# A split held back, transposes dealt out anew behind the loop, and one wait less in step 1

## The chip, the cores and the metric

The kernel runs on one core of a Trainium2 chip. The metric is the device time of one execution in microseconds (us); the time before is the median of three executions. The core's engines are TensorE (PE, matmuls; its weight loads are listed as PEld), VectorE (DVE), ScalarE (ACT), GpSimd (POOL) and SyncE (SP), which here only issues DMAs. Each engine works through its own list of instructions in order; between engines there are semaphores: an instruction adds to one when it is done, and another engine waits for a count before it goes on.

## What is computed

The reference, cut to what matters, on 8 blocks of 128 tokens with 512 features:

```python
x = layernorm(x + delays(x))          # by autocorrelation (FFT): rows shifted by the best 6 lags, softmax-weighted
# cross attention: 32 heads of 128, keys and values from ctx, a bias per head, a mask
h   = rmsnorm(x) ;  q, k, v = h @ w_q.T, ctx @ w_k.T, ctx @ w_v.T
p   = softmax(where(mask, q @ k.T + bias, -inf))
x   = layernorm(x + (x + (p @ v) @ w_out.T))
# feed forward: 512 -> 1024 -> 512, and a routed part through 256 latent features
h   = relu(x @ up_w) ** 2 @ down_w
r   = ((x @ fc1_w) @ expert_w) * sum(top2(x @ gate_w)) @ fc2_w
x   = layernorm(x + layernorm(h + r) * gamma + beta)
```

All is in float32. A product is made of three matmuls: each operand is split into a rounded high part and the low rest (`_hi`, `_lo`), and hi*lo, lo*hi and hi*hi are summed in PSUM (`mm3`, L1848 to L1852).

## The kernel before, in words

A long first stage (to about 373 us) makes the autocorrelation part, the first layernorm and all keys and values, which go to DRAM. Then comes the attention, 16 pairs of heads with 4 steps each, 64 steps in all (`units`). Step n is head j % 2 of pair g on half j // 2 of the tokens (4 blocks), n = 4g + j. Behind these steps comes the feed forward part in two halves of 4 blocks.

All orders are written out by hand, one list for each engine. PE's list for a step is in `pair_pe` (L2077): `project(n + 2)` makes the queries two steps ahead, `turn_probs(n)` transposes the probabilities of step n on PE (L2016), `outputs(n - 3)` multiplies two blocks of attended values by the output weights, `attend(n)` multiplies probabilities by values (L1856, L1857), `scores(n + 2)` multiplies queries by keys (also L1856, L1857). In the first pair the outputs are missing and the queries are made one step further ahead: the order there is `project(2)`, `scores(1)`, `turn_probs(0)`, `project(3)`, `attend(0)`, `scores(2)`, `turn_probs(1)`, `attend(1)`, `scores(3)`, `project(4)`, `turn_probs(2)`, `attend(2)`.

`project(n)` writes PSUM bank 0 (`psQ`), except that the first three write banks 4, 5 and 1 (`q_bank` says where ACT finds them). Before it writes, it waits until the queries of the projection before it have been split (`s_q_lo`, counted by DVE). `project(3)` waits as well for the last sum of the key and value stage (`s_c[C12]`), which read bank 0.

What the other engines do in a step: ACT copies the high part of keys, values, queries (`mix<-psum`) and turned probabilities (`pt<-psum`), and makes the exponentials. DVE makes the low part of the turned probabilities and of the queries (L1394), adds bias and mask to the scores (`softmax_in`, L1485), takes the minimum (L1492), sums the attended values (L1509, L1514), scales the exponentials (`softmax_out`, L1499 to L1503), and adds the outputs to the rows in `acc` (`add_out`, L1519). POOL makes the low parts of keys and values (L711) and bias and mask (`bias_and_mask`, L764).

Behind the loop the order around the change is this. The rows of a block are complete when the last `add_out` of it is done. DVE then takes its mean and variance (`y_stats`, L1678, L1680), POOL raises the variance to the power -1/2 (`y_power`, L896 and L898), DVE norms the rows in place (`x2`, L1684, counted by `s_x2_ready`), PE transposes them into bank 2 or 3 (`x2_transposes`, L2115), ACT copies the high part (`x2_hi`) and DVE makes the low part (`x2_lo`). Of the first half the blocks are 0 to 3; blocks 4 to 7 get their last outputs (of steps 62 and 63) in the same stretch. These products are cut up: `outputs(o, g, first_tile, which, heads)` makes those of the blocks in `which` and of the heads in `heads`, 3 matmuls for each pair of them. The second head's (heads = (1,)) need the attended values of step 63, which DVE completes late (`s_a_lo`). `fuse` multiplies the expert weights by the weights of fc2, 12 matmuls; it needs POOL's low part of fc2 (`split_low(FC2)`, L886). Then `up(0, 0)`, the first product of the feed forward part, needs the low parts of all four blocks (`s_x2_lo`) and waits until all outputs have been added (`s_o_add`), since it writes a bank that held outputs.

POOL's list behind the loop (L940 to L954) is `y_power(0)`, `y_power(1)`, `split_low(FC2)`, `y_power(2)`, `y_power(3)`, then, when four blocks are normed, the low parts of three pieces of the weights of the second layer (`DOWN`), then beta and the later blocks.

Of the kernel before, what the change touches and what calls it, by code (L numbers as in the profile page):

```python
# [24 lines left out]
PAIRS = H // 2  # L25
# [3 lines left out]
LC = LAT // P  # L29
# [25 lines left out]
def build(nc, t):  # L55
    units = 4 * PAIRS
    with ExitStack() as ctx:
# [3 lines left out]
        def sem(name):  # L61
            return ctx.enter_context(nc.semaphore(name))
# [31 lines left out]
        wo = [mix[:, (2 * i + 1) * PIECE:(2 * i + 2) * PIECE].rearrange("p (a n) -> p a n", a=2) for i in (0, 1)]  # L94
# [30 lines left out]
        banks = [psum[:, i] for i in range(8)]  # L125
# [20 lines left out]
        def out_banks(o):  # L146
            return LATE.get(o, psO) if isinstance(o, int) else psO
# [67 lines left out]
        s_q_lo = sem("q_lo")  # L215
# [10 lines left out]
        s_a_lo = sem("a_lo")  # L226
# [10 lines left out]
        s_o_add = sem("o_add")  # L237
# [9 lines left out]
        s_x2_ready = sem("x2_ready")  # L247
# [7 lines left out]
        s_fused_mm = sem("fused_mm")  # L255
# [186 lines left out]
        UP, FC1, EXPERT, FC2, DOWN = (0, 1, 2, 3), 4, 5, 6, (7, 8, 9, 10)  # L442
        BY_VECTOR = (10,)
        expert_turned = [wvq[i][:, PIECE:PIECE + LC * LAT].rearrange("p (c n) -> p c n", c=LC) for i in (0, 1)]
# [40 lines left out]
        def ffn_src(k):  # L485
            return raw[:, ffn_slot(k), 0:LC * LAT if k == EXPERT else PIECE]

        def low_done(k):

            if k in BY_VECTOR:  # L490
                return s_f_lo, BY_VECTOR.index(k) + 1
            return s_fp_lo, k + 1 - len([b for b in BY_VECTOR if b < k])
# [13 lines left out]
        def tile_cols(tile):  # L506
            return slice(tile * P, (tile + 1) * P)
# [188 lines left out]
        def _(pool):  # L696
# [187 lines left out]
            def split_low(k):  # L884
                pool.wait_ge(s_f_hi, k + 1)
                nc.gpsimd.tensor_tensor(ffn_dst(1, k), ffn_src(k), ffn_dst(0, k), ALU.subtract  # L886
                                        ).then_inc(s_fp_lo, 1)
# [5 lines left out]
            def power(s_out, var, mid, dst):  # L893

                g = nc.gpsimd
                g.tensor_scalar(mid, var, EPS, None, ALU.add).then_inc(s_var_eps, 1)  # L896
                pool.wait_ge(s_var_eps, next(powers))
                g.tensor_tensor(dst, mid, half_pow[:, :], ALU.pow).then_inc(s_out, 1)  # L898
# [5 lines left out]
            def y_power(tile):  # L904
                pool.wait_ge(s_y_stats_b, tile + 1)
                power(s_rstd, mv[:, tile, 1:2], stat[:, tile, 0:1], stat[:, tile, 1:2])
# [32 lines left out]

            y_power(0)  # L940
            y_power(1)
            split_low(FC2)
            y_power(2)
            y_power(3)
# [445 lines left out]
        def _(dve):  # L1390
# [125 lines left out]
            def add_out(o, i, tile):  # L1516

                dve.wait_ge(s_o_mm, 2 * o + i + 1)
                v.tensor_tensor(acc[:, tile, :], out_banks(o)[i][:, :], acc[:, tile, :], ALU.add).then_inc(s_o_add, 1)  # L1519
# [209 lines left out]
            def x2_lo(tile):  # L1729
                dve.wait_ge(s_x2_hi, tile + 1)  # L1730
                lo_part(xn[1][:, :, tile_cols(tile)], banks[2 + tile % 2][:, :].rearrange("p (c n) -> p c n", c=DC),
                        xn[0][:, :, tile_cols(tile)]).then_inc(s_x2_lo, 1)
# [61 lines left out]
            x2_lo(1)  # L1794
            x2(2)
            x2(3)
            for i in range(2):
                add_out(units - 2, i, 4 + i)
            x2_lo(2)
            x2_lo(3)  # L1800
            for i in range(2):
                add_out(units - 1, i, 6 + i)
# [42 lines left out]
        def _(pe):  # L1845
            mm = nc.tensor.matmul

            def mm3(out, lhs, rhs, first, last):  # L1848

                mm(out, lhs(0), rhs(1), start=first, stop=False)  # L1850
                mm(out, lhs(1), rhs(0), start=False, stop=False)  # L1851
                return mm(out, lhs(0), rhs(0), start=False, stop=last)  # L1852
# [125 lines left out]
            def project(n, g, j, out):  # L1978

                hp, hf = j % 2, j // 2  # L1980
                if isinstance(g, int):
                    pe.wait_ge(s_wq_lo, 2 * g + hp + 1)
                else:
                    pe.wait_ge(s_wq_lo, 2 * g + (hp + 1))
                if isinstance(n, int) and n < 3:
                    if n == 2:
                        pe.wait_ge(s_tu4, GROUPS - 1)
                    else:
                        pe.wait_ge(s_xt_lo, B)
                else:  # L1990
                    if isinstance(n, int) and n == 3:
                        pe.wait_ge(s_c[C12], GROUPS)
                    pe.wait_ge(s_q_lo, n)
                for c in range(DC):
                    last = mm3(out[:, :], lambda i: wq[i][:, hp, c, :],
                               lambda i: xn[i][:, c, hf * HALF:(hf + 1) * HALF], c == 0, c == DC - 1)
                last.then_inc(s_q_mm, 1)
# [33 lines left out]
            def outputs(o, g, first_tile, which=range(2), heads=range(2)):  # L2031

                hf = first_tile // HB
                pe.wait_ge(s_wo_lo, g + 1)
                if due(4 * g + 2 * hf + heads[-1] + 1):
                    pe.wait_ge(s_a_lo, 4 * g + 2 * hf + heads[-1] + 1)
                for i in which:
                    lt = slice(((first_tile + i) % HB) * P, ((first_tile + i) % HB + 1) * P)

                    if isinstance(o, int) and o in LATE:  # L2040
                        pe.wait_ge(s_q_lo, units)
                        pe.wait_ge(s_scores_full, 4 * units)
                        pe.wait_ge(s_o_add, 2 * (o - 2) + i + 1)
                    elif not isinstance(o, int) or due(2 * o + i - 1):
                        pe.wait_ge(s_o_add, 2 * o + (i - 1))
                    for hp in heads:
                        last = mm3(out_banks(o)[i][:, :], lambda i_: at[i_][:, hf, hp, lt], lambda i_: wo_of(g)[i_][:, hp, :],
                                   hp == 0, hp == 1)
                    if heads[-1] == 1:
                        last.then_inc(s_o_mm, 1)  # L2050
# [52 lines left out]
            def x2_transposes(tile):  # L2103
                pe.wait_ge(s_x2_ready, tile + 1)
                if tile == 0:
                    pe.wait_ge(s_t_lo, units)
                    pe.wait_ge(s_o_add, 2 * (units - 4))
                elif tile == HB:
                    pe.wait_ge(s_lg_copied, 1)
                elif tile == HB + 1:  # L2110
                    pe.wait_ge(s_route, HB)
                elif tile > 1:
                    pe.wait_ge(s_x2_lo, tile - 1)
                for c in range(DC):
                    last = nc.tensor.transpose(banks[2 + tile % 2][:, c * P:(c + 1) * P],  # L2115
                                               acc[:, tile, c * P:(c + 1) * P], ident[:, :])
                last.then_inc(s_x2_mm, 1)
# [11 lines left out]

            def up(hf, o):  # L2130
                n = IC * hf + o
                if n == 0:
                    pe.wait_ge(s_q_lo, units)
                    pe.wait_ge(s_o_add, 2 * units)
                    pe.wait_ge(s_x2_lo, HB)
                    for k in UP:
                        pe.wait_ge(*low_done(k))
                if due(n - 1):
                    pe.wait_ge(s_up_lo, n - 1)
                for c in range(DC):  # L2140
                    last = mm3(banks[o % 2][:, :], lambda i: cx[i][:, c, tile_cols(o)],
                               lambda i: xn[i][:, c, half_cols(hf)], c == 0, c == DC - 1)
                last.then_inc(s_up_mm, 1)

            def fuse():
                pe.wait_ge(*low_done(EXPERT))
                pe.wait_ge(*low_done(FC2))
                pe.wait_ge(s_a_lo, units)
                for o in range(LC):
                    for c in range(LC):  # L2150
                        last = mm3(banks[4 + o][:, :], lambda i: expert_turned[i][:, c, tile_cols(o)],
                                   lambda i: wo[i][:, c, :], c == 0, c == LC - 1)
                    last.then_inc(s_fused_mm, 1)

            def logits(hf):

# [65 lines left out]
            outputs(units - 2, PAIRS - 1, 4, (0, 1), (0,))  # L2222
            x2_transposes(0)
            outputs(units - 1, PAIRS - 1, 6, (0,), (0,))
            x2_transposes(1)
            outputs(units - 2, PAIRS - 1, 4, (0, 1), (1,))
            outputs(units - 1, PAIRS - 1, 6, (0,), (1,))
            x2_transposes(2)
            outputs(units - 1, PAIRS - 1, 6, (1,))
            x2_transposes(3)  # L2230
            fuse()
            for hf in range(2):
                up(hf, 0)
                x_latent(hf)
# [84 lines left out]
```

## Time and profile before

| | us |
|---|---|
| median of three executions (1015.55 to 1016.0) | 1015.81 |
| the profiled execution, its own time | 1014.95 |
| its span, first to last instruction | 1013.1 |
| PE busy | 987.2 (97%) |
| DVE busy | 714.5 (71%) |
| POOL busy | 555.0 (55%) |
| ACT busy | 517.7 (51%) |

Times of the trace count from the first instruction. A row of a timeline has the start, the duration, the engine, the line of the kernel, the operation, what is written from what, and in brackets the idle time of the engine ahead of it, with what ended it. A matmul's duration covers its way through the array, so the next one starts before it ends; the time from start to start is what PE pays.

### The profile page before, as it was taken

To read this page: it belongs to the slowest core of one execution; us is meant where nothing else is said; L and a number is where in the kernel's file an instruction comes from. 1 tells how busy PE (TensorE), PEld (TensorE's weight loads), DVE (VectorE), ACT (ScalarE), POOL (GpSimd) and SP (SyncE) were. 2 spreads that over 40 slices of the span, in tenths; PEclk is the share of its full clock that TensorE was granted. 3 is DMA by queue.
4 is the path that set the end of the run, shared out by engine and by line. 5 is a ranking of instruction groups with operands and counts; after the bars stand their busy time and mean duration, and the time that the engine had idled before them with its cause. 6 is when DMAs were issued, how large, how long until landed. Compare 5 with 4: busy or idle time off the path is not lost.

```text
span 1013.1 us, 18530 instructions
## 1 busy us (share of the span) xinstructions
PE 987.2 (97%) x5652; PEld 859.6 (85%) x5652; DVE 714.5 (71%) x1710; ACT 517.7 (51%) x1276; POOL 555.0 (55%) x505
## 2 busy tenths in 40 slices
PE   8999999999999997999999999999999999899996
PEld 7888788899999986888888888888888888678785
DVE  5768676576556646978787878787888788842526
ACT  6755444442222236666666566666666666444260
POOL 0345867555345436856765666666656665851113
PEclk9999999999999998999999999999999999999998
DMA  7543444454444346333332333422343323300011
GB/s 270 176 157 125 157 156 161 152 212 143 167 167 158 123 133 210 96 108 107 106 121 86 98 106 109 127 88 94 101 125 110 98 78 105 115 1 1 1 42 41
DMA packets 57585, 119.81 MB, mean 118 GB/s; under 512 B 7232, under 2 KB 11328, under 8 KB 57536
## 3 DMA queue, kind: packets, MB, share of 16 engines
q1 hardware_dynamic: 57536, 119.19, 35.0%
q8 instruction: 27, 0.44, 0.2%
q14 instruction: 22, 0.18, 0.1%
HBM read 83.51 MB, written 35.65 MB: 118 GB/s over the span
## 4 chain that ended last, share of the span: by engine, by line
PE 74%; DVE 3%; POOL 1%; ACT 0%; issue 0%; POOLq 0%; DVEq 0%; ACTq 0%
PE psum L1850 20%; PE psum L1852 20%; PE psum L1851 20%; PE psum L1856 8%; PE psum L1857 3%; PE psum L2016 3%; POOL stat L918 0%; POOL wvq_lo L886 0%; DVE st L1760 0%; DVE smx L1758 0%; DVE acc L1684 0%; DVE pt L1394 0%; POOL cx_lo L886 0%; DVE xn_lo L1394 0%; DVE acc L1777 0%
## 5 line engine op out<-in xcount | busy, mean ns | idle before, releaser
L711 POOL TENSOR_TENSOR mix<-kf,mix 128x512 fp32r<-128x512 f32 x64 | 83.1, 1298 | 162.7 <-ACT mix L970 161.8
L1850 PE MATMUL psum<-mix,av_hi 128*128 128x256 f32 (+1 forms) x496 | 171.8, 346 | 0.0
L1850 PE MATMUL psum<-xn_lo,ext_hi 128*128 128x512 f32 x256 | 104.7, 409 | 3.0 <-DVE mix L1394 3.0
L1852 PE MATMUL psum<-xn_hi,ext_hi 128*128 128x512 f32 x256 | 100.9, 394 | 0.0
L1850 PEld LDWEIGHTS psum<-mix,av_hi 128*128 128x128 f32 x496 | 94.3, 190 | 7.5
L1851 PE MATMUL psum<-xn_hi,ext_lo 128*128 128x512 f32 x256 | 100.5, 393 | 0.0
L1184 ACT ACTIVATE smx<-smx,nmin 128x128 f32<-128x128 f32 x256 | 99.2, 394 | 2.2 <-DVE nmin L1492 2.2
L1852 PE MATMUL psum<-mix,av_hi 128*128 128x512 f32 x240 | 94.3, 393 | 0.0
L1851 PE MATMUL psum<-mix,av_lo 128*128 128x512 f32 x240 | 93.8, 391 | 0.0
L970 ACT ACTIVATE mix<-psum 128x512 fp32r<-128x512 f32 x70 | 41.7, 597 | 89.9 <-PE psum L1852 87.1
L1394 DVE TENSOR_TENSOR pt<-psum,pt 128x512 fp32r<-128x512 f32 x66 | 45.6, 691 | 59.4 <-ACT pt L970 59.4
L1519 DVE TENSOR_TENSOR acc<-psum,acc 128x512 f32<-128x512 f32 x128 | 87.0, 681 | 0.0
L711 POOL TENSOR_TENSOR av_lo<-wvq_hi,av_hi 128x512 fp32r<-128x512 f32 x64 | 83.0, 1298 | 0.7 <-ACT av_hi L970 0.7
L764 POOL TENSOR_TENSOR smx<-far,bias 128x512 f32<-128x512 f32 x64 | 83.2, 1299 | 0.3 <-DMA v_blocks<-smx 0.3
L970 ACT ACTIVATE mix<-raw 128x256 fp32r<-128x256 f32 (+1 forms) x93 | 49.9, 540 | 57.9 <-PE psum L1852 51.8
L970 ACT ACTIVATE av_hi<-psum 128x512 fp32r<-128x512 f32 x74 | 43.9, 593 | 68.9 <-PE psum L1857 68.6
L1856 PE MATMUL psum<-pt,av_hi 128*128 128x256 f32 x256 | 63.4, 325 | 5.0 <-DVE pt L1394 4.6
L1485 DVE TENSOR_TENSOR smx<-psum,smx 128x512 f32<-128x512 f32 x64 | 44.2, 691 | 33.8 <-PE psum L1857 32.9
L789 POOL TENSOR_TENSOR mix<-raw,mix 128x256 fp32r<-128x256 f32 x45 | 34.5, 767 | 58.3 <-ACT mix L970 58.1
L1856 PE MATMUL psum<-mix 128*128 128x256 f32 x256 | 66.4, 336 | 0.0
L1080 ACT ACTIVATE smx<-psum 128x512 f32<-128x512 f32 x31 | 18.3, 590 | 92.7 <-PE psum L1852 92.7
L1394 DVE TENSOR_TENSOR mix<-psum,mix 128x512 fp32r<-128x512 f32 x70 | 47.6, 681 | 17.1 <-ACT mix L970 17.1
(274 smaller groups left out, 3172.4 us busy)
## 6 DMA issues: line engine op xcount, KB each, us to landing
kf<-k_blocks SPq DMA_DIRECT2D x64, 256.0 KB, 2.7
wvq_hi<-v_blocks SPq DMA_DIRECT2D x64, 256.0 KB, 2.9
raw<-in_wk SPq DMA_DIRECT2D x16, 512.0 KB, 3.6
k_blocks<-far SPq DMA_DIRECT2D x32, 256.0 KB, 2.3
raw<-in_wv SPq DMA_DIRECT2D x16, 512.0 KB, 4.5
v_blocks<-rows SPq DMA_DIRECT2D x32, 256.0 KB, 2.2
raw<-in_wq SPq DMA_DIRECT2D x16, 512.0 KB, 3.2
raw<-in_wo SPq DMA_DIRECT2D x16, 512.0 KB, 3.3
```

The source lines that it names most:

```text
L711: g.tensor_tensor(dst_lo, src, dst_hi, ALU.subtract).then_inc(s_lo, 1)
L764: nc.gpsimd.tensor_tensor(bm, far[:, HB * hf:HB * hf + HB, :], g_, ALU.subtract).then_inc(s_bm_ready, 1)
L789: g.tensor_tensor(weights_of(1, w, block), by_chunk_of(w, part(w, block)), weights_of(0, w, block), ALU.subtract).then_inc(s_ks_plo, 1)
L970: return a.activation(dst, src, ACT.Copy)
L1184: a.activation(soft[parity][:, b, :], soft[parity][:, b, :], ACT.Exp, bias=nmin[:, b:b + 1], scale=-1.0, accum_out=esum[:, 0, b:b + 1]).th ...
L1394: return v.tensor_tensor(dst, src, hi, ALU.subtract)
L1485: v.tensor_tensor(s, psS[:, :, 0], bm, ALU.add).then_inc(s_scores_sum, 1)
L1519: v.tensor_tensor(acc[:, tile, :], out_banks(o)[i][:, :], acc[:, tile, :], ALU.add).then_inc(s_o_add, 1)
L1850: mm(out, lhs(0), rhs(1), start=first, stop=False)
L1851: mm(out, lhs(1), rhs(0), start=False, stop=False)
L1852: return mm(out, lhs(0), rhs(0), start=False, stop=last)
L1856: mm(out, lhs(0), rhs_both, start=True, stop=False)
```

## The change

On POOL the split of fc2's weights waits until two blocks are normed. On PE the pieces behind the loop are put in another order, and `fuse` is cut into its two halves. On DVE the two additions of step 62 are put around `x2_lo(2)`. `up(0, 0)` waits for three fewer additions, `up(0, 1)` for two of those three; `down`, which is unchanged, waits for all as before. And `project(3)` no longer waits for the split of the queries of `project(2)`.

```diff
@@ POOL, behind the loop
             y_power(0)
             y_power(1)
+            pool.wait_ge(s_x2_ready, 2)
             split_low(FC2)
             y_power(2)
             y_power(3)
@@ DVE, behind the loop
             x2_lo(1)
             x2(2)
             x2(3)
-            for i in range(2):
-                add_out(units - 2, i, 4 + i)
+            add_out(units - 2, 0, 4)
             x2_lo(2)
+            add_out(units - 2, 1, 5)
             x2_lo(3)
@@ PE, project(n, ...)
                     if isinstance(n, int) and n == 3:
                         pe.wait_ge(s_c[C12], GROUPS)
-                    pe.wait_ge(s_q_lo, n)
+                    else:
+                        pe.wait_ge(s_q_lo, n)
@@ PE, up(hf, o)
+                if n == 1:
+                    pe.wait_ge(s_o_add, 2 * (units - 1) + 1)
                 if n == 0:
                     pe.wait_ge(s_q_lo, units)
-                    pe.wait_ge(s_o_add, 2 * units)
+                    pe.wait_ge(s_o_add, 2 * (units - 2) + 1)
@@ PE, fuse: one half of the columns in a call
-            def fuse():
-                pe.wait_ge(*low_done(EXPERT))
-                pe.wait_ge(*low_done(FC2))
-                pe.wait_ge(s_a_lo, units)
-                for o in range(LC):
+            def fuse(o):
+                if o == 0:
+                    (the three waits)
...
@@ PE, behind the loop
             outputs(units - 2, PAIRS - 1, 4, (0, 1), (0,))
             x2_transposes(0)
             outputs(units - 1, PAIRS - 1, 6, (0,), (0,))
+            outputs(units - 2, PAIRS - 1, 4, (0, 1), (1,))
             x2_transposes(1)
-            outputs(units - 2, PAIRS - 1, 4, (0, 1), (1,))
             outputs(units - 1, PAIRS - 1, 6, (0,), (1,))
+            outputs(units - 1, PAIRS - 1, 6, (1,))
             x2_transposes(2)
-            outputs(units - 1, PAIRS - 1, 6, (1,))
+            fuse(0)
             x2_transposes(3)
-            fuse()
+            fuse(1)
```

## Rows read from the trace of the kernel before

**Rows 1.** Waits of PE, whole run: who <- for whom: us in total, times, longest.

```profile
PE psum L1856 <- DVE pt L1394: 4.6, 2, 3.1
PE psum L1850 <- DVE mix L1394: 3.0, 1, 3.0
PE psum L2115 <- DVE acc L1684: 2.8, 2, 1.7
```

**Rows 2.** Timeline of PE, first steps of the loop.

```profile
376.86 0.66 PE L2016 MATMUL psum<-ident,smx 128*128 128x128 f32 x4
380.55 0.47 PE L1850 MATMUL psum<-xn_lo,ext_hi 128*128 128x512 f32 x1 [3.04 <-DVE mix L1394]
...
383.37 0.28 PE L1856 MATMUL psum<-pt,av_hi 128*128 128x256 f32 x1
...
385.17 0.62 PE L2016 MATMUL psum<-ident,smx 128*128 128x128 f32 x4
388.88 0.55 PE L1856 MATMUL psum<-pt,av_hi 128*128 128x256 f32 x1 [3.09 <-DVE pt L1394]
...
396.74 0.60 PE L2016 MATMUL psum<-ident,smx 128*128 128x128 f32 x4
398.81 0.39 PE L1856 MATMUL psum<-pt,av_hi 128*128 128x256 f32 x1 [1.47 <-DVE pt L1394]
```

**Rows 3.** Timeline of DVE, first steps of the loop.

```profile
379.73 0.68 DVE L1394 TENSOR_TENSOR mix<-psum,mix 128x512 fp32r<-128x512 f32 x1
...
381.92 1.52 DVE L1503 TENSOR_TENSOR smx<-smx,esum 128x512 f32<-128x512 f32 x1
385.37 0.69 DVE L1485 TENSOR_TENSOR smx<-psum,smx 128x512 f32<-128x512 f32 x1 [1.93 <-PE psum L1857]
```

**Rows 4.** Timeline of POOL, first steps of the loop.

```profile
381.59 1.30 POOL L764 TENSOR_TENSOR smx<-far,bias 128x512 f32<-128x512 f32 x1
```

**Rows 5.** By stretch: length, busy PE, PEld, DVE, ACT, POOL; granted clock; DMA.

```profile
388.00:390.00 2.00, 1.12 (x5) 1.12 (x6) 1.76 (x5) 1.60 (x9) 2.00 (x3) 0.73 0.50 190
390.00:392.00 2.00, 2.00 (x11) 2.00 (x10) 1.62 (x2) 0.60 (x1) 1.10 (x1) 0.50 0.41 88
...
396.00:398.00 2.00, 1.34 (x8) 0.89 (x7) 0.00 (x0) 1.06 (x3) 2.00 (x2) 1.00 0.66 224
```

**Rows 6.** The same view in short stretches, where the clock fell and rose.

```profile
388.90:389.00 0.10, 0.10 (x1) 0.10 (x1) 0.10 (x1) 0.10 (x1) 0.10 (x1) 0.69 0.76 287
...
395.70:395.80 0.10, 0.10 (x1) 0.05 (x1) 0.00 (x0) 0.00 (x0) 0.10 (x1) 0.68 0.37 20
```

**Rows 7.** Timeline of PE, behind the loop.

```profile
874.35 0.66 PE L2115 MATMUL psum<-ident,acc 128*128 128x128 f32 x4
874.76 0.47 PE L1850 MATMUL psum<-ext_lo,av_hi 128*128 128x512 f32 x1
...
877.39 0.66 PE L2115 MATMUL psum<-ident,acc 128*128 128x128 f32 x4 [1.70 <-DVE acc L1684]
...
881.23 0.66 PE L2115 MATMUL psum<-ident,acc 128*128 128x128 f32 x4 [1.09 <-DVE acc L1684]
...
883.46 0.48 PE L1850 MATMUL psum<-mix,wvq_hi 128*128 128x512 f32 x1
...
886.36 0.47 PE L1850 MATMUL psum<-xn_lo,cx_hi 128*128 128x512 f32 x1
```

**Rows 8.** Timeline of DVE, behind the loop.

```profile
868.26 1.34 DVE L1519 TENSOR_TENSOR acc<-psum,acc 128x512 f32<-128x512 f32 x2
...
873.75 0.55 DVE L1684 TENSOR_SCALAR acc<-acc,mv,stat 128x512 f32<-128x512 f32 x1 [0.75 <-POOL stat L898]
...
875.53 1.80 DVE L1684 TENSOR_SCALAR acc<-acc,mv,stat 128x512 f32<-128x512 f32 x1
...
877.86 0.68 DVE L1678 BATCH_NORM_STATS2 st<-acc 128x6 f32<-128x512 f32 x1
...
879.46 1.25 DVE L1394 TENSOR_TENSOR xn_lo<-psum,xn_hi 128x512 fp32r<-128x512 f32 x2
880.63 1.00 DVE L1684 TENSOR_SCALAR acc<-acc,mv,stat 128x512 f32<-128x512 f32 x2
...
884.37 0.69 DVE L1394 TENSOR_TENSOR xn_lo<-psum,xn_hi 128x512 fp32r<-128x512 f32 x1 [0.95 <-ACT xn_hi L970]
```

**Rows 9.** Timeline of POOL, behind the loop.

```profile
868.86 3.66 POOL L886 TENSOR_TENSOR wvq_lo<-raw,wvq_hi 128x1024 fp32r<-128x1024 f32 x2
...
873.99 0.73 POOL L898 TENSOR_TENSOR stat<-stat,half_pow 128x1 f32<-128x1 f32 x1
874.69 2.36 POOL L886 TENSOR_TENSOR mix<-raw,mix 128x1024 fp32r<-128x1024 f32 x1
878.84 0.22 POOL L896 TENSOR_SCALAR stat<-mv 128x1 f32<-128x1 f32 x1 [1.79 <-DVE mv L1680]
...
879.99 0.56 POOL L898 TENSOR_TENSOR stat<-stat,half_pow 128x1 f32<-128x1 f32 x1
881.71 2.41 POOL L886 TENSOR_TENSOR kf<-raw,kf 128x1024 fp32r<-128x1024 f32 x1 [1.16 <-DVE acc L1684]
```

**Rows 10.** Timeline of ACT, behind the loop.

```profile
883.74 0.60 ACT L970 ACTIVATE xn_hi<-psum 128x512 fp32r<-128x512 f32 x1 [1.22 <-PE psum L2115]
```

**Rows 11.** DVE's L1503: ns least/median/most, first and last start.

```profile
L1503 DVE TENSOR_TENSOR smx<-smx,esum x64: 691/692/2590, 376.1 to 865.7; 128x512 f32<-128x512 f32 x64
```

More of the change, by code:

```diff
@@ L2143, in up @@
                 last.then_inc(s_up_mm, 1)
-            def fuse():
-                pe.wait_ge(*low_done(EXPERT))
-                pe.wait_ge(*low_done(FC2))
-                pe.wait_ge(s_a_lo, units)
-                for o in range(LC):
[L2150 to L2153, printed above, removed]
+            def fuse(o):
+                if o == 0:
+                    pe.wait_ge(*low_done(EXPERT))
+                    pe.wait_ge(*low_done(FC2))
+                    pe.wait_ge(s_a_lo, units)
+                for c in range(LC):
+                    last = mm3(banks[4 + o][:, :], lambda i: expert_turned[i][:, c, tile_cols(o)],
+                               lambda i: wo[i][:, c, :], c == 0, c == LC - 1)
+                last.then_inc(s_fused_mm, 1)
             def logits(hf):
```

## The prediction

> **What bounds the kernel now.** I read the page first: PE is busy 97% of the span, so a change counts only where PE stands still or waits for its clock. The next view is the list of PE's waits [rows 1]. Three kinds carry nearly all of the idle time that this change can reach: two waits of attend for the low part of turned probabilities (4.6 us), one wait for the low part of queries (3.0), two waits of the block transposes for a normed block (2.8). The timelines say where they lie: the first two kinds in the first three steps of the loop [rows 2], the third behind the loop [rows 7]. Between them, over some 460 us, these rows put no wait, so what is won in the first steps is carried through the loop. The last view is the granted clock by stretch [rows 5, 6]: at 388.9 it falls to 0.50 (1.2 of 2.4 GHz), after PE had stood 3.04 and 3.09 us with 5 us of work between, and rises at 395.7, after 6.8 us.
>
> **Step 1: the wait dropped.** project(3) starts at 380.55, after 3.04 us idle, released by the low part of the queries of project(2), done at 379.73 + 0.68 = 380.41 [rows 2, 3]. Without that wait it starts when the four transposes of 376.86 are through. Four transposes cost 0.41 to the next start (874.35 to 874.76 [rows 7]), so 377.27. It takes 383.37 - 380.55 = 2.82: done at 380.09. attend(0) and scores(2) take 385.17 - 383.37 = 1.80: done at 381.89; the query part that scores(2) needs (380.41) is there in time.
>
> What is late next: the probabilities of step 1. DVE makes them until 381.92 + 1.52 = 383.44 whatever PE does [rows 3], so PE's next transposes start at 383.50 instead of 385.17. The following attend(1) hangs on DVE: its softmax addition at 385.37 waited 1.93 for scores(2) and now starts at 383.47 (DVE free at 383.44, the mask ready at 381.59 + 1.30 = 382.89 [rows 4]). From that addition to attend(1) it is 388.88 - 385.37 = 3.51, so attend(1) moves to 386.98: **1.90 us earlier**. Of the 3.04 taken away the rest becomes a new wait for the probabilities.
>
> Then the clock. From attend(1) to the next transposes it is 396.74 - 388.88 = 7.86 us, nearly all at half clock. At full clock the same work is 1.80 (attend, scores) + 2.82 (project) = 4.62, so the fall costs 3.24. After the change PE has between 381.89 and 386.98, 5.1 us, only four transposes: a thinner stretch than either before 388.9. So I take it that the clock falls again. If all 6.8 us at half clock lie on work, the cost is again 3.24 and the gain stays 1.90; if it falls while PE still stands, say 1.5 us before 386.98, it costs 0.75 less: 2.65. I take 2.3. The ends for this step are 1.90 + 3.24 = 5.14 (the clock stays up) and, if the executions that were timed before did not have the fall and those after do, 2.3 - 3.24 = -0.9.
>
> **Behind the loop.** Up to the first product of step 63 (874.76 [rows 7]) nothing changes. These 3 matmuls end at 875.5 (12 matmuls of fuse take 886.36 - 883.46 = 2.90, so 0.24 each). Then come six products of the second head, ahead of the transposes of block 1. They need the attended values of step 63, which DVE finishes as it turns to the norm of block 1, about 875.62 [rows 8]; so 875.68 to 877.14. Meanwhile block 1 is normed. Before, this took 1.80 (875.53 to 877.33) beside POOL's split of fc2 (874.69 to 877.05); the norm of block 0 took 0.55 [rows 8, 9]. With the split held, it ends at 876.1. Transposes of block 1 at 877.14 to 877.55, no wait (1.70 gone), then the last nine products, 2.2: 879.7.
>
> DVE goes on from 876.1: one addition (0.60, half of the pair at 868.26 less its overlap), two sets of statistics (879.46 - 877.86 = 1.60) to 878.3, two low parts (880.63 - 879.46 = 1.17) to 879.47. POOL splits fc2 from 876.15 to 878.55. The two powers are queued behind it: they took 878.84 to 880.55, so 0.86 each, now done at 879.4 and 880.26. So block 2 is normed at 879.5 to 880.0, block 3 at 880.3 to 880.8. Here POOL's queue, with the held split, is as late as DVE, and costs block 3 about 0.3. PE: transposes of block 2 at 880.05 (0.35 idle, where 1.09 was); first half of fuse 880.46 to 881.91 (the split it needs was done at 878.55, 1.9 us of cover); transposes of block 3 to 882.32; second half to 883.77. The low part of block 3 follows its transposes: four take 0.66 to the result (882.57), ACT's copy 0.60, DVE's part 0.69, with three hand-overs of 0.03 (884.34 to 884.37 [rows 8, 10]): 883.95. DVE's two split additions fit around it: 880.8 to 882.6. up(0, 0) starts at 883.95, where it was 886.36: **2.4 us earlier**. The additions of step 63 (two, 1.28) now fall under up's 12 matmuls; up(0, 1), behind x_latent too, finds them done. The splits of the second layer's weights start at 880.85 instead of 881.71 [rows 9]. Whatever follows hangs on PE and moves along.
>
> Do additions and statistics suffer beside the moved split? The pair at 868.26 took 1.34, partly beside the split of 868.86 [rows 8, 9]: no. From below: if the norm of block 1 still takes until 877.33, the rest follows as before with the powers at 880.7 and 881.5, and up starts at 885.1: 1.2.
>
> One rule speaks against this part. The Trainium skill's "SBUF — State Buffer", section "Who interferes with whom", says that DVE in its two-port modes and GpSimd exclude each other for a whole instruction, whoever starts first. By it the norm of block 2, at 879.5, starts under POOL's second power (879.4 to 880.26) and would be held to 880.26. The rows say otherwise for a power: the norm of block 0 took 0.55 at 873.75 under the power of 873.99, which itself took 0.73 where the later one took 0.56 [rows 8, 9]. By the rule the transposes of block 2 start 0.7 later and the gain behind the loop is 1.7; by the rows 2.4. I go by the rows.
>
> **Sum.** 2.3 + 2.4 = 4.7 us. The profiled execution took 1014.95 (span 1013.1), so 1010.25 of its kind; the median of the timed runs is 0.86 above it, so 1011.1.
>
> **Rivals.**
> - The clock stays up. For it: PE's two idle pieces are 1.6 and 3.1 us, not longer than before. Against it: only transposes lie between. 5.14 + 2.4 = 7.54: 1008.3. Chance 0.17.
> - POOL's second power (to 880.26) holds the norm of block 2, so that its transposes and all behind them come 0.7 later: 2.3 + 1.7 = 4.0: 1011.8. Against: the norm of block 0 [rows 8, 9]. Chance 0.10. This is what the State Buffer page's rule, above, would make of it.
> - The norm of block 1 was not slow because of POOL. For it: it is one row. Against: DVE's L1503 shows the same pattern, 1.52 (ending at 383.44) beside POOL's 381.59 to 382.89, where the median is 0.69 [rows 3, 4, 11]. 2.3 + 1.2 = 3.5: 1012.3. Chance 0.06.
> - The dropped wait isn't what holds project(3); another count is late too, and step 1 gains nothing. Against: the row names the queries' low part and starts 0.14 after it. 2.4: 1013.4. Chance 0.04.
> - The fall of the clock is new in the timed runs: -0.9 + 2.4 = 1.5: 1014.3, no measurable change. For it: it is seen in one execution only. Chance 0.07.
> - Slower: the clock falls at 386.98 and PE, thinly fed in these steps (1.47 idle at 398.81 too), doesn't get it back for long. Half of the closed time is lost; it outweighs 7.54 once the clock is down for 15.1 us, beyond 402.1; up to 412 it is 12.5 - 7.54 = 5.0 slower: 1020.8. Against: before, 6.8 us of half-speed work raised it [rows 6]. Chance 0.04.
>
> **How the numbers follow.** The forecast has 0.52. A measurement of this kernel tells some 0.2% (2 us) from no change. Faster: all but the last two rivals and some of the fourth, 0.87; within 0.2%: 0.08; slower 0.05. The range holds the bounds of step 1 and of the part behind the loop: from the clock that stays up (1008.3, less 0.5 for the runs' spread) to step 1 or the norm failing alone (1013.4): 1007.8 to 1013.4.
>
> **What would show it.** Right: PE's row for project(3) directly behind the transposes, without idle; a new wait of 1.6 us before the next transposes, for DVE's L1503; attend(1) 1.9 earlier; the norm of block 1 at 0.55; no wait at the transposes of block 1, and under 0.5 at those of block 2; up(0, 0) 2.4 earlier against the loop's end. Wrong: the granted clock at 1.00 through 385 to 396, or at 0.50 for longer than 6.8 us; a norm of block 2 or 3 over 0.8; a wait inside the loop that wasn't there.

## The result and the profile after

| | before | after |
|---|---|---|
| median beside each other, 5 executions of each | 1015.81 us | 1009.57 us |
| the profiled execution, its own time | 1014.95 | 1009.37 |
| its span | 1013.1 | 1007.5 |
| PE busy | 987.2 | 985.2 |

The ratio is 0.9949, interval 0.9936 to 0.9962: 5.2 us faster (3.9 to 6.5); the two medians lie 6.2 apart, the two profiled spans 5.6. The forecast was 1011.1 in a range of 1007.8 to 1013.4. In the file of after a line stands one or two higher than in before: the transposes behind the loop are L2117, DVE's norm is L1685, its scaling of the probabilities L1504.

PE's waits, whole run (who <- for whom: us in total, times, longest); they answer to [rows 1]:

```profile
PE psum L1857 <- DVE pt L1395: 5.5, 2, 4.0
...
PE psum L1851 <- DVE mix L1395: 0.7, 1, 0.7
PE psum L2018 <- DVE smx L1504: 0.6, 2, 0.4
...
PE psum L2117 <- DVE acc L1685: 0.2, 1, 0.2
```

The wait of project(3) for queries, 3.0, is gone (the 0.7 of the same form lies at 7.7 us, in the first stage), and the waits for normed blocks fell from 2.8 to 0.2. The waits of attend grew from 4.6 to 5.5: a part of what was taken away came back there. Where these lie, PE's timeline shows; it answers to [rows 2] down to 395.58, then to [rows 7]:

```profile
376.72 0.66 PE L2018 MATMUL psum<-ident,smx 128*128 128x128 f32 x4 [0.41 <-DVE smx L1504]
377.13 0.48 PE L1851 MATMUL psum<-xn_lo,ext_hi 128*128 128x512 f32 x1
...
379.97 0.28 PE L1857 MATMUL psum<-pt,av_hi 128*128 128x256 f32 x1
...
382.16 0.65 PE L2018 MATMUL psum<-ident,smx 128*128 128x128 f32 x4 [0.24 <-DVE smx L1504]
386.84 0.58 PE L1857 MATMUL psum<-pt,av_hi 128*128 128x256 f32 x1 [4.02 <-DVE pt L1395]
...
393.51 0.60 PE L2018 MATMUL psum<-ident,smx 128*128 128x128 f32 x4
395.58 0.39 PE L1857 MATMUL psum<-pt,av_hi 128*128 128x256 f32 x1 [1.47 <-DVE pt L1395]
...
871.11 0.66 PE L2117 MATMUL psum<-ident,acc 128*128 128x128 f32 x4
...
873.94 0.60 PE L2117 MATMUL psum<-ident,acc 128*128 128x128 f32 x4
...
876.79 0.66 PE L2117 MATMUL psum<-ident,acc 128*128 128x128 f32 x4 [0.16 <-DVE acc L1685]
...
878.67 0.60 PE L2117 MATMUL psum<-ident,acc 128*128 128x128 f32 x4
...
880.84 0.47 PE L1851 MATMUL psum<-xn_lo,cx_hi 128*128 128x512 f32 x1 [0.17 <-issue]
```

project(3) stands at 377.13, right behind its transposes. From the first transposes to attend(1) it is now 10.12 us (386.84 - 376.72), where it was 12.02: 1.90 less. Behind the loop the transposes of block 1 have no wait (1.70 before) and those of block 2 one of 0.16 (1.09 before); from the transposes of block 0 to up(0, 0) it is 9.73, where it was 12.01: 2.28 less.

The 5.6 us of the span lie so: 0.14 before the first transposes (376.86 to 376.72); 3.10 from there to the transposes of block 0, all of it in the first three steps but 0.01 (attend(2) moved by 3.23, the transposes of block 0 by 3.24); 2.28 behind the loop; 0.1 behind up(0, 0).

DVE's timeline, first steps and behind the loop, answers to [rows 3, 8]:

```profile
380.14 0.20 DVE L1500 TENSOR_SCALAR esum<-esum 128x4 f32<-128x4 f32 x1 [0.25 <-ACT smx L1185]
...
380.59 1.51 DVE L1504 TENSOR_TENSOR smx<-smx,esum 128x512 f32<-128x512 f32 x1
383.33 0.69 DVE L1486 TENSOR_TENSOR smx<-psum,smx 128x512 f32<-128x512 f32 x1 [1.22 <-POOL smx L764]
...
872.29 0.54 DVE L1685 TENSOR_SCALAR acc<-acc,mv,stat 128x512 f32<-128x512 f32 x1
...
876.18 0.55 DVE L1685 TENSOR_SCALAR acc<-acc,mv,stat 128x512 f32<-128x512 f32 x1
877.18 0.55 DVE L1685 TENSOR_SCALAR acc<-acc,mv,stat 128x512 f32<-128x512 f32 x1 [0.45 <-POOL stat L898]
...
879.93 0.69 DVE L1395 TENSOR_TENSOR xn_lo<-psum,xn_hi 128x512 fp32r<-128x512 f32 x1 [0.41 <-ACT xn_hi L971]
880.54 1.28 DVE L1520 TENSOR_TENSOR acc<-psum,acc 128x512 f32<-128x512 f32 x2
```

And POOL's, beside it, to [rows 4, 9]:

```profile
380.28 1.28 POOL L711 TENSOR_TENSOR av_lo<-wvq_hi,av_hi 128x512 fp32r<-128x512 f32 x1
381.52 1.72 POOL L764 TENSOR_TENSOR smx<-far,bias 128x512 f32<-128x512 f32 x1
...
872.91 2.41 POOL L886 TENSOR_TENSOR mix<-raw,mix 128x1024 fp32r<-128x1024 f32 x1 [1.44 <-DVE acc L1685]
...
875.58 0.57 POOL L898 TENSOR_TENSOR stat<-stat,half_pow 128x1 f32<-128x1 f32 x1
876.13 0.22 POOL L896 TENSOR_SCALAR stat<-mv 128x1 f32<-128x1 f32 x1
876.43 0.72 POOL L898 TENSOR_TENSOR stat<-stat,half_pow 128x1 f32<-128x1 f32 x1
877.81 2.39 POOL L886 TENSOR_TENSOR kf<-raw,kf 128x1024 fp32r<-128x1024 f32 x1 [0.66 <-DVE acc L1685]
```

The split of fc2 waits 1.44 and starts at 872.91, when the norm of block 1 (872.29 + 0.54) is through; that norm takes 0.54 instead of 1.80. In the first steps DVE and POOL hold each other up: DVE's scaling of the probabilities took 1.51 beside POOL's L711 (median 0.69 in [rows 11]), and POOL's mask, ready to start at 381.52, took 1.72 beside the rest of the scaling (1.30 in [rows 4]). So DVE's next addition waited 1.22 for the mask.

The clock, by stretch (length, busy PE, PEld, DVE, ACT, POOL; granted clock; DMA), answers to [rows 5]:

```profile
384.00:386.00 2.00, 0.00 (x0) 0.00 (x0) 1.97 (x11) 1.04 (x4) 2.00 (x3) 0.58 1.03 404
386.00:388.00 2.00, 1.16 (x5) 1.16 (x6) 2.00 (x4) 1.27 (x8) 2.00 (x2) 0.50 1.03 383
388.00:390.00 2.00, 2.00 (x11) 2.00 (x11) 1.05 (x3) 0.60 (x1) 0.16 (x1) 0.50 0.91 265
390.00:392.00 2.00, 2.00 (x9) 1.74 (x9) 1.41 (x3) 1.39 (x3) 0.68 (x1) 0.72 0.12 45
392.00:394.00 2.00, 2.00 (x12) 1.53 (x10) 1.41 (x9) 0.58 (x2) 2.00 (x3) 1.00 0.18 15
```

and to [rows 6], where it fell and rose:

```profile
384.30:384.40 0.10, 0.00 (x0) 0.00 (x0) 0.10 (x1) 0.10 (x1) 0.10 (x1) 0.51 1.29 492
...
391.10:391.20 0.10, 0.10 (x1) 0.08 (x1) 0.10 (x1) 0.10 (x2) 0.00 (x0) 0.86 0.00 0
```

It is down (0.50, 1.2 GHz) for 6.8 us again, from 384.3 to 391.1, but 2.5 of these lie on the wait of PE that ends at 386.84, and only 4.3 on work. Before, nearly all lay on work. From attend(1) to the next transposes it is 6.67, where it was 7.86 and would be 4.62 at full clock.

### The profile page after: what moved, and what is told of

Read it like the earlier page. It is cut to its first block, busy times and chain, and to the rows that moved or that the text cites. A ratio compares the mean times of both kernels' runs of the same rounds, so it can differ in the third digit from the quotient of the medians.

```text
span 1007.5 us, 18531 instructions
## 1 busy us (share of the span) xinstructions
PE 985.2 (98%) x5652; PEld 858.4 (85%) x5652; DVE 712.7 (71%) x1710; ACT 517.9 (51%) x1276; POOL 555.2 (55%) x505
## 4 chain that ended last, share of the span: by engine, by line
PE 73%; DVE 3%; POOL 2%; ACT 0%; issue 0%; DMA 0%; POOLq 0%; DVEq 0%
PE psum L1851 20%; PE psum L1853 19%; PE psum L1852 19%; PE psum L1857 8%; PE psum L1858 3%; PE psum L2018 3%; POOL av_lo L711 0%; POOL stat L918 0%; POOL wvq_lo L886 0%; POOL smx L764 0%; DVE st L1761 0%; DVE smx L1759 0%; DMA v_blocks<-smx 0%; POOL cx_lo L886 0%; DVE xn_lo L1395 0%
## 5 line engine op out<-in xcount | busy, mean ns | idle before, releaser
L711 POOL TENSOR_TENSOR mix<-kf,mix 128x512 fp32r<-128x512 f32 x64 | 83.0, 1297 | 160.1 <-ACT mix L971 160.1
L711 POOL TENSOR_TENSOR av_lo<-wvq_hi,av_hi 128x512 fp32r<-128x512 f32 x64 | 83.0, 1297 | 1.1 <-ACT av_hi L971 1.1
```

Of the source, the lines that this page charges most:

```text
L711: g.tensor_tensor(dst_lo, src, dst_hi, ALU.subtract).then_inc(s_lo, 1)
```

## The experiments

The theory: the change is two independent gains. In step 1 PE no longer waits for queries, and what of that is kept depends on where the fall of the clock lies. Behind the loop the held split takes POOL out of the way of one norm, and the new order gives PE work while norms are made. Times below are behind the first transposes (F, 376.72 in after) and behind the transposes of block 0 (T, 871.11), so that executions can be laid over each other. Of a kernel that was executed once, these positions count, not its time. With the whole change behind the loop, up(0, 0) stood 9.73 to 9.74 behind T in four executions, and 9.95 in a fifth.

**Each half alone.** Before, with the wait of step 1 dropped and nothing else:

```diff
                     if isinstance(n, int) and n == 3:
                         pe.wait_ge(s_c[C12], GROUPS)
-                    pe.wait_ge(s_q_lo, n)
+                    else:
+                        pe.wait_ge(s_q_lo, n)
```

> The kernel before, with the dropped wait of project(3) alone. Theory (the two parts are independent and add up): in the loop's first steps all is as in the changed kernel (no idle before project(3), attend(1) 2.0 and attend(2) 3.1 us earlier than before), the loop keeps it, and behind the loop the old waits of 1.7 and 1.1 us stand, with up(0, 0) 12.0 us after the transposes of block 0. Time 3.1 below before: 1012.7. Rival (the first steps' gain past 1.9 us is only where the clock happened to fall in one execution): 1.9 below, 1013.9, with the clock down for more than 4.3 us of PE's work.

Measured: 1011.6 us, ratio 0.9969 (0.9957 to 0.9982). attend(1) starts 10.13 behind F, T comes 495.13 behind F (497.49 before, 494.39 after); up(0, 0) is 12.02 behind T, as before. The time is 3.1 lower, as expected, but in the profiled execution attend(2) came only 2.35 earlier against F, not 3.1: there the clock fell at 386.2, and 5.8 us of its fall lay on work, as the rival said of the clock.

After, with that wait put back:

```diff
-                    else:
-                        pe.wait_ge(s_q_lo, n)
+                    pe.wait_ge(s_q_lo, n)
```

> The changed kernel with the wait of project(3) put back. Theory: 3.0 us idle before project(3), the clock down from about 388.9 to 395.7 as before, attend(2) at about 398.8; behind the loop up(0, 0) 9.7 us after the transposes of block 0, as in the changed kernel. Time 2.3 below before: 1013.5. Rival (the part behind the loop gains only because the loop ends earlier against the weight transfers): up(0, 0) again 11 to 12 us after the transposes, 1015.8.

Measured: 1013.5, ratio 0.9984 (0.9975 to 0.9993). up(0, 0) is 9.73 behind T, as after. The two ratios multiply to 0.9953, against 0.9949 for both: the halves add up. In its profiled execution the clock fell twice in the first steps, which was not expected: from 378.8, while PE stood for 2.81 us ahead of project(3), to 385.6, and again from 392.4 to 395.8. T came 498.46 behind F, 1.0 later than in the trace of before.

**The hold.** After, without the hold of POOL:

```diff
             y_power(1)
-            pool.wait_ge(s_x2_ready, 2)
             split_low(FC2)
```

> The changed kernel without the hold of fc2's split. Theory (POOL's split blocks the norm of block 1, and DVE's delay runs through to block 3): the norm of block 1 takes 1.8 us again, ending with the split; the transposes of block 1 still don't wait (six products lie ahead of them), those of block 2 wait over 1 us; up(0, 0) 10.7 to 10.9 after the transposes of block 0 instead of 9.7; time 1.1 above the changed kernel, 1010.7. Rival 1 (the new order alone covers it, the hold is worth nothing): up at 9.7, 1009.6. Rival 2 (the norm of block 1 was slow for another reason): it takes 0.55 without the hold too.

Measured: 1011.27, ratio 0.9966 (0.9952 to 0.9979); up(0, 0) 10.95 behind T. DVE's row for the norm of block 1:

```profile
873.02 1.82 DVE L1684 TENSOR_SCALAR acc<-acc,mv,stat 128x512 f32<-128x512 f32 x1
```

and POOL's for the split, back in its old place:

```profile
872.18 2.38 POOL L886 TENSOR_TENSOR mix<-raw,mix 128x1024 fp32r<-128x1024 f32 x1
```

The norm ends at 874.84, the split at 874.56: the norm is done a little after the split, as in [rows 8, 9]. So the 1.80 of before was POOL's doing, and holding the split is what makes it 0.54. The transposes of block 2 wait 1.10 again.

The hold alone, in before:

```diff
             y_power(1)
+            pool.wait_ge(s_x2_ready, 2)
             split_low(FC2)
```

> The kernel before with the hold of fc2's split alone, old order on PE. Theory (the hold frees the norm of block 1, and what then sets the end is block 2, normed 5.65 us after the transposes of block 0): the norm of block 1 0.55; transposes of block 1 1.8 us after those of block 0 (3.04 before), of block 2 5.7 after (6.9 before) with a wait of 1.2; up(0, 0) 10.8 after (12.0 before). Rival (the hold only moves POOL's work onto the powers, which then hold block 2): transposes of block 2 6.9 after, up 12.0.

Measured in one execution: 1014.81, with two falls of the clock in the first steps (379.4 to 386.2 and 393.0 to 396.5). PE's rows for the transposes of block 0 and for up(0, 0), and DVE's for the norm of block 1:

```profile
875.48 0.66 PE L2116 MATMUL psum<-ident,acc 128*128 128x128 f32 x4
...
886.29 0.47 PE L1851 MATMUL psum<-xn_lo,cx_hi 128*128 128x512 f32 x1
```

```profile
876.67 0.54 DVE L1685 TENSOR_SCALAR acc<-acc,mv,stat 128x512 f32<-128x512 f32 x1
```

The norm takes 0.54, its transposes still wait 0.43, those of block 2 1.16, and up(0, 0) is 10.81 behind T. The hold alone gives 1.2, everything else behind the loop without it 1.1, and both together 2.28: these two add up.

**The halves of the weight product.** After, with both halves behind the last transposes:

```diff
             x2_transposes(2)
-            fuse(0)
             x2_transposes(3)
+            fuse(0)
             fuse(1)
```

> The changed kernel with both halves of fuse behind the transposes of block 3. Theory (with the hold, block 3 is normed 0.9 us after the transposes of block 2 start, so dealing out fuse fills a wait of only 0.5): transposes of block 3 wait 0.5 us, up(0, 0) 9.9 after the transposes of block 0 instead of 9.7. Rival (the dealing is what brings the second half of the gain): up 10.7 or later.

Measured in one execution: 1009.98; the transposes of block 3 wait 0.34 for their norm, up(0, 0) is 9.92 behind T. Dealing out the halves is worth about 0.2 of the 2.3. The row of the wait shows it; the position alone would not, with the 9.95 seen once with the halves dealt out.

**The additions that up(0, 0) no longer waits for.** After, with the old wait:

```diff
-                    pe.wait_ge(s_o_add, 2 * (units - 2) + 1)
+                    pe.wait_ge(s_o_add, 2 * units)
```

> The changed kernel with up(0, 0) waiting again for all additions of outputs, the two of step 63 included; the rest as changed. Theory: in the changed kernel these two (1.28 us for the pair, from 9.43 us behind the transposes of block 0, ending 10.71 behind them) run under up's first matmuls, which start at 9.73; with the wait, up(0, 0) starts at about 10.76 behind the transposes of block 0, 1.0 later, with a wait for DVE's addition, and the profiled execution takes about 1.0 longer. Rival: the additions aren't what ends last there, up(0, 0) starts at 9.7 to 9.9 as in the changed kernel.

Measured in one execution: 1010.18. PE's row for up(0, 0), with the transposes of block 0 at 870.82:

```profile
881.64 0.47 PE L1851 MATMUL psum<-xn_lo,cx_hi 128*128 128x512 f32 x1 [1.26 <-DVE acc L1520]
```

10.82 behind T: without the shorter count 1.1 of the gain would have become a wait for additions. The hold alone, with the old order and the old count, had stood at 10.81. So the hold pays by itself, while the new order beside it brings nothing until the count is shorter. What the shorter count would do without the new order was not run, nor DVE's two additions put apart.

**The clock.** After, with 12 matmuls behind the transposes of step 1, at the place of the 4.0 us wait; their results are read by nobody, and nothing else differs:

```diff
                     turn_probs(n, j % 2)
+                    if is_first(g) and j == 1:
+                        for _ in range(12):
+                            mm(banks[3][:, :], xn[0][:, 0, 0:P], xn[0][:, 0, 0:HALF], start=True, stop=True)
```

> The changed kernel with 12 more matmuls, whose results nobody reads, behind the transposes of step 1, where PE stands 4.0 us. Theory (the clock fell because PE had almost nothing to do between 381.9 and 386.8): granted clock 1.00 through 382 to 396, attend(1) not later than 386.9, the next transposes 4.6 us behind it instead of 6.7; time 2.0 below the changed kernel, 1007.5. Rival (the clock falls for PE's 1 to 3 us gaps whatever lies between, or the added work delays attend(1)): clock 0.50 somewhere in 384 to 396, no gain, 1009.6 or more.

Measured: 1007.83, ratio 0.9937 (0.9923 to 0.995). PE's rows:

```profile
383.15 0.66 PE L2018 MATMUL psum<-ident,smx 128*128 128x128 f32 x4 [1.47 <-DVE smx L1504]
383.56 3.00 PE L2095 MATMUL psum<-xn_hi 128*128 128x512 f32 x12
386.52 0.39 PE L1857 MATMUL psum<-pt,av_hi 128*128 128x256 f32 x1
...
391.25 0.60 PE L2018 MATMUL psum<-ident,smx 128*128 128x128 f32 x4
393.32 0.39 PE L1857 MATMUL psum<-pt,av_hi 128*128 128x256 f32 x1 [1.47 <-DVE pt L1395]
```

The filler fits the wait (attend(1) 10.05 behind F, as in the kernel without the hold, where the transposes came as late). The clock in the stretches where it was down:

```profile
384.00:386.00 2.00, 2.00 (x11) 1.62 (x10) 2.00 (x11) 1.21 (x5) 2.00 (x3) 1.00 0.99 381
386.00:388.00 2.00, 2.00 (x16) 1.62 (x14) 2.00 (x3) 1.25 (x7) 2.00 (x2) 1.00 1.06 397
388.00:390.00 2.00, 2.00 (x13) 1.74 (x12) 1.90 (x5) 1.62 (x4) 0.61 (x1) 1.00 1.04 351
```

From attend(1) to the next transposes it is 4.73 (6.67 in after, 7.86 in before), and T is 492.37 behind F, 5.12 less than before. The price of the fall is shown by taking it away. In the timed runs it is less clear: 0.9937 against the 0.9949 of the changed kernel is 1.2 us, not the 2.0 expected, and the intervals overlap.

**The changed kernel again, beside a filler with the mask first.** The first is the changed kernel as it is; the second is the kernel with the filler, where POOL also makes the mask of step 2 ahead of the low part of the values:

```diff
                         k_lo(n + 2, j2)
-                        v_lo(n + 2, j2)
-                        bias_and_mask(n + 2, g2, j2)
+                        if is_first(g) and j == 0:
+                            bias_and_mask(n + 2, g2, j2)
+                            v_lo(n + 2, j2)
...
```

> The changed kernel once more, beside the others of this set. Theory (the clock falls in nearly every execution, at a time that varies, and in some of them lies more on work than in others): 4.5 to 6.3 below the kernel before, and up(0, 0) 9.7 us after the transposes of block 0. Rival (the first result, 6.2 below, was one of chance): 4.5 or less below.

> The changed kernel with the 12 idle-time matmuls behind the transposes of step 1, and with POOL making the mask of step 2 ahead of the low values of step 2. Theory (attend(1) hangs on POOL's mask only where DVE gets its scaling of the probabilities through early; else on that scaling, which POOL's operations block either way): where the scaling ends near 382.1, attend(1) at 385.6 instead of 386.8; where it ends near 383.1, attend(1) at 386.5 as without the swap. Clock at 1.00 in both. Time 2.0 to 3.2 below the changed kernel. Rival (POOL's order is what binds attend(1) in every case): attend(1) at 385.6 whatever the scaling does, 3.2 below.

Measured on one chip: 1009.98 for the changed kernel (0.9946, 0.9932 to 0.9959; five executions of 1009.14 to 1010.58) and 1007.21 with filler and mask (0.9923, 0.991 to 0.9937; 1006.85 to 1008.47). All five executions of the second lie below all five of the first. Its ratio is the lowest here, but its interval overlaps with that of the filler alone. In the traced execution the mask had no part in it: DVE's scaling ended late, beside POOL, and attend(1) came 3.36 behind the transposes of step 1, with the filler alone 3.37. The other order, in which the scaling ends early and the mask was expected to matter, did not come up, so what the swap is worth there is not shown. The granted clock of the changed kernel in this execution:

```profile
384.00:386.00 2.00, 0.00 (x0) 0.00 (x0) 1.97 (x11) 1.04 (x4) 2.00 (x3) 1.00 1.00 390
386.00:388.00 2.00, 1.10 (x5) 1.10 (x6) 2.00 (x4) 1.33 (x8) 2.00 (x2) 0.69 1.06 399
388.00:390.00 2.00, 2.00 (x12) 2.00 (x11) 1.13 (x3) 0.60 (x1) 0.23 (x1) 0.50 1.01 317
390.00:392.00 2.00, 2.00 (x8) 1.71 (x7) 1.35 (x3) 1.32 (x3) 0.61 (x1) 0.50 0.17 66
392.00:394.00 2.00, 2.00 (x7) 1.52 (x7) 1.48 (x10) 0.34 (x1) 2.00 (x3) 0.61 0.04 10
```

Its PE starts the first transposes at 376.77, the next at 382.23 and attend(1) at 386.90, each 0.05 to 0.07 behind the other execution. Yet the clock fell at about 386.8, 2.4 later, with work at once behind it, and attend(2) came 1.2 later.

## Why the prediction was right, and where it was off

**project(3) without idle: right.** It starts at 377.13 and attend(0) at 379.97; forecast 377.27 and 380.09 with all of it 0.14 later.

**attend(1) 1.90 earlier: right, by another path.** The forecast had DVE make the probabilities "until 381.92 + 1.52 = 383.44 whatever PE does" and so a new wait of 1.6 ahead of the next transposes. The scaling ended at 382.10, and that wait was 0.24. DVE's small operation on the sums (L1500, 128x4) started at 380.14, ahead of POOL's 380.28, and took 0.20; in before its twin started behind POOL's 380.34, took 1.03 and pushed the scaling to 381.92:

```profile
380.64 1.03 DVE L1499 TENSOR_SCALAR esum<-esum 128x4 f32<-128x4 f32 x1 [0.24 <-ACT smx L1184]
```

```profile
380.34 1.30 POOL L711 TENSOR_TENSOR av_lo<-wvq_hi,av_hi 128x512 fp32r<-128x512 f32 x1
```

But in after the scaling then held up POOL's mask (1.72), the addition started at 383.33 and attend(1) at 386.84. In the kernels without the hold, with the filler, with the fuse whole and with the old count the order was the other one: 1.46 to 1.48 of wait ahead of the transposes, as forecast, and attend(1) 10.03 to 10.05 behind F instead of 10.12. Both ways cost nearly the same, since scaling and mask stand one behind the other in either order: from the start of POOL's L711 to DVE's addition it is 3.05 in after and 2.98 without the hold. The forecast did not know this, so that its 1.90 held in the other order too was luck.

**The clock: the mechanism right, the term mis-sized.** The fall came again and lasted 6.8 us, as forecast. The step that was off is "if it falls while PE still stands, say 1.5 us before 386.98, it costs 0.75 less: 2.65. I take 2.3": it fell 2.5 before PE resumed, and the step gained 3.10. That is 0.8 of the 0.9 by which the gain of the span, 5.6, exceeds the 4.7 of the sum. The 2.65 rested on the guess of 1.5, which no row gave. Six executions without the wait and without filler show the spread: T comes 494.25 to 495.55 behind F (494.39, 494.25 and 494.39 where the fall lies 2.3 to 2.6 us on the wait; 495.13, 495.23 and 495.55 where it lies 1.0 or less on it), which is 1.94 to 3.24 less than the 497.49 of before. The forecast of 2.3 lies inside, but before was itself read from one execution: the two others that kept the wait (the tail alone and the hold alone) took 498.46 and 498.82, each with two falls. So the mean gain of step 1 is larger than one trace of before could tell: 498.26 less 494.82 is 3.4, and alone in its timed runs it was 3.1 (0.31% of 1014.8).

**Behind the loop, 2.4: right.** It was 2.28. The norm of block 1 takes 0.54 (forecast 0.55), the transposes of block 1 wait for nothing, those of block 2 wait 0.16 (forecast 0.35), and up(0, 0) stands 0.17 behind the last product, with the low part of block 3 done at 880.62 (879.93 + 0.69 on DVE) and the additions of step 63 behind it, under up's matmuls. The moved split cost DVE's additions and statistics nothing: 0.68 and 0.66 at 872.74 to 874.82 beside it.

**The rivals.** The clock that stays up did not happen, and what it would have given in step 1, 5.14, was met by the filler (5.12). That the norm of block 1 was not slow because of POOL is refuted by the kernel without the hold (1.82) and by the hold alone (0.54). The dropped wait was the binding one: alone it is worth 3.1. No trace shows the fall as new, nor a clock that stays down beyond 6.8 us at a time; both would have been slower. That POOL's power holds the norm of block 2: the norm started at 876.18 under POOL's one-column operation of 876.13, ran on beside the power of 876.43 and took 0.55; the power took 0.72 instead of 0.57. By the rule of the Trainium skill's "SBUF — State Buffer", section "Who interferes with whom", one of the two would have stood until the other was done. The rows agree with it where POOL's operation is a whole tensor (1.80 and 1.82 for the norm), not where it has one column.

What stays open is why the clock falls at 384.3 in one execution of the changed kernel and at 386.8 in another, with PE's starts alike to 0.02 us between them.

## What to carry to other kernels

Before a wait is taken away, work out who is late next and let the sum end there: of 3.0 us here 1.9 were left before the share of the clock. Ask of each part of a change whether it pays alone: behind the loop the hold did (1.2), while the new order beside it needed the shorter count. A long GpSimd operation that isn't urgent is best held until a short VectorE operation on the path is through. Where PE stands for several microseconds beside thin work, price the clock too: 12 matmuls that nobody reads, put into a wait of 2.7 to 4.0 us, gave back another 1.9 to 3.2 us between F and T (492.37 against 494.25 to 495.55).

## What the runs showed of the hardware

The moment at which the clock falls is not fixed by when PE works in these steps. Beside the pair above (384.3 and 386.8), three kernels started the transposes of step 1 at 6.68 behind F and attend(1) at 10.04 to 10.05, and their clock fell 9.5 (without the hold), 7.7 (old count) and 7.4 (fuse whole) behind F. The length of the fall is more regular than its place: in the first steps, the first fall lasted 6.8 us in each of the nine traces that have one, and the second fall in the two that have two (the tail alone, the hold alone) lasted 3.4. Its price is about half of what of it lies on work: 3.24 for 6.8 us in before, 2.05 for 4.3 us in after, both against 4.62 at full clock.

And the holding of the two engines goes both ways: DVE's scaling (two operands in SBUF) took 1.51 instead of 0.69 under POOL's L711, POOL's mask 1.72 instead of 1.30 under the scaling, and even an operation of DVE on 4 columns took 1.03 instead of 0.20 when it came second.
